# Decoder layer on one core: weights loaded by converting transfers, exactness check moved into the feed-forward, two buffers for q, k, v

**Trace summary.** One profiled execution on the slowest core, in us unless ns is written; L12 is line 12 of the kernel. 1 busy time (PEld: TensorE's weight loads), 2 busy tenths in 40 slices (PEclk: granted clock), 3 DMA queues, 4 the chain that ended last, 5 costly groups with the idle time before them and its releaser, 6 DMA issues.

```text
span 419.1 us, 5134 instructions
## 1 busy us (share of the span) xinstructions
PE 393.7 (94%) x1902; PEld 328.1 (78%) x1902; DVE 187.8 (45%) x375; ACT 186.6 (45%) x310; POOL 39.8 (10%) x59
## 2 busy tenths in 40 slices
PE   8997959589999999999999999999999999999991
PEld 4886748478888789888888898888888888888891
DVE  2349595887665531464322126361312373421134
ACT  1335556648797553454334236342524264242420
POOL 1005080530420000000000000010000000100002
PEclk9999697899999999999999999999999999999997
DMA  7817261233146300000100000001000000100001
GB/s 248 354 52 232 104 225 55 76 120 149 52 150 199 104 0 2 0 2 0 50 2 0 1 2 0 0 0 50 0 0 1 0 2 0 50 2 0 0 2 56
DMA packets 7673, 24.52 MB, mean 59 GB/s; under 512 B 1184, under 2 KB 1888, under 8 KB 7648
## 3 DMA queue, kind: packets, MB, share of 16 engines
q1 hardware_dynamic: 6576, 22.61, 15.3%
q10 hardware_dynamic: 1072, 1.59, 1.1%
HBM read 20.01 MB, written 2.10 MB: 53 GB/s over the span
## 4 chain that ended last, share of the span: by engine, by line
PE 75%; issue 6%; ACT 6%; DVE 4%; DMA 4%; POOL 3%; SPq 0%; POOLq 0%; DVEq 0%; ACTq 0%
PE ps L1071 47%; PE ps L1036 13%; PE ps L1103 7%; DMA wout<-in_wout 2%; DMA late_stage<-in_ffn_w 2%; PE ps L921 2%; PE ps L979 2%; POOL rstd L368 1%; ACT W L441 1%; PE ps L934 1%; PE ps L905 1%; ACT x L457 1%; POOL rstd L373 1%; DVE late_stage L622 1%; DVE stats L635 1%
## 5 line engine op out<-in xcount | busy, mean ns | idle before, releaser
L1071 PE MATMUL ps<-h_hi,W 128*128 128x512 f32 x512 | 199.6, 390 | 0.3 <-ACT W L441 0.3
L1071 PE MATMUL ps<-h_lo,W 128*128 128x512 f32 x512 | 199.2, 389 | 0.0
L747 DVE TENSOR_TENSOR h_lo<-hf,h_hi 128x512 fp32r<-128x512 f32 x96 | 63.7, 691 | 146.7 <-ACT h_hi L527 146.3
L1071 PEld LDWEIGHTS ps<-h_hi,W 128*128 128x128 f32 x512 | 96.1, 188 | 20.6 <-issue 0.7
L1071 PEld LDWEIGHTS ps<-h_lo,W 128*128 128x128 f32 x512 | 96.1, 188 | 19.8
L559 ACT ACTIVATE hf<-ps,scales 128x512 f32<-128x512 f32 x64 | 40.6, 686 | 117.0 <-PE ps L1071 116.9
L527 ACT CAST h_hi<-hf 128x512 fp32r<-128x512 f32 x96 | 56.1, 621 | 1.3 <-DVE hf L788 1.3
L1036 PE MATMUL ps<-xs_hi,W 128*128 128x512 f32 x128 | 50.6, 395 | 1.3 <-DVE res L694 1.3
L1036 PE MATMUL ps<-xs_lo,W 128*128 128x512 f32 x128 | 49.9, 390 | 0.0
L368 POOL TENSOR_TENSOR rstd<-mv,eps 128x4 f32<-128x4 f32 (+2 forms) x14 | 9.0, 645 | 341.4 <-DVE mv L640 341.4
L535 ACT ACTIVATE hf<-ps,scales 128x512 f32<-128x512 f32 x32 | 22.0, 689 | 38.7 <-PE ps L1036 38.7
(11 more groups left out here) (92 smaller groups left out, 302.2 us busy)
## 6 DMA issues: line engine op xcount, KB each, us to landing
stage<-in_ffn_w SPq DMA_DIRECT2D x8, 768.0 KB, 4.3
late_stage<-in_ffn_w SPq DMA_DIRECT2D x10, 512.0 KB, 3.9
x_all<-x SPq DMA_DIRECT2D x4, 512.0 KB, 4.0
xT<-in_x_feat SPq DMA_DIRECT2D x3, 512.0 KB, 5.2
xt<-in_x_tok SPq DMA_DIRECT2D x3, 512.0 KB, 3.9
layer_out<-fin SPq DMA_DIRECT2D x3, 512.0 KB, 2.6
wv<-in_wv SPq DMA_DIRECT2D x2, 512.0 KB, 7.4
wout<-in_wout SPq DMA_DIRECT2D x2, 512.0 KB, 9.4
```

The lines of the kernel that those rows point to most:

```text
L747: nc.vector.tensor_tensor(h[1][:, tile % FK, :], hf[tile % HF][:, :], h[0][:, tile % FK, :].bitcast(F32), ALU.subtract).then_inc(h_ready, 1)
L1071: mm = nc.tensor.matmul(bank(slot, b), W[:, c:c + P], h[part][:, k, :], start=(k == 0 and part == 0 and not finer), stop=(k == FK - 1 and ...
```

**Old kernel.**

- median time: 419.74 us (418.52 to 419.87)
- profiled execution, its own time: 421.0 us
- its span: 419.1 us
- PE busy: 393.7 us (94%)
- DVE busy: 187.8 us (45%)
- ACT busy: 186.6 us (45%)
- POOL busy: 39.8 us (10%)
- mean granted TensorE clock: 0.973
- first gate matmul (L1036): 82.99 us
- last matmul of the hidden layers ends, last chunk: 402.78 us

**Task.**

```python
# linear attention, causal, 64 wide
Q  = elu(x @ Wq.T) + 1 ; Kf = elu(x @ Wk.T) + 1 ; V = x @ Wv.T
out = einsum(Q, cumsum(Kf (x) V)) / (einsum(Q, cumsum(Kf)) + 1e-6)
x = layernorm(x + out @ Wo.T)
# cross attention, 16 heads; query i sees only keys j with j % 2048 == i:
# a row of the context where there is one, the mean of all values where there is none
x = layernorm(x + attended @ Wout + bout)
# feed-forward, hidden 1024, ternary weights with a scale for each output
h = silu(tlin(x, w1)) * tlin(x, w2)
h = gelu(tlin(h, h1)) ; h = gelu(tlin(h, h2))
x = layernorm(x + tlin(h, w3))
```

**Modification.**

- The staging buffers, ScalarE's rounding copies and the looks of the attention go. GpSimd's queue loads W in six pieces by transfers from float32 to float32r.
- The check is now that every weight is an integer of 8 bits. Its 32 looks are spread over all four feed-forward chunks, one behind each pair of hidden tiles: SP loads a 1408-column piece again, VectorE copies it to int8, and compares the two. Sum and flag come in the last chunk; TensorE makes the flag's matmul ahead of that chunk's output matmuls.
- Where the flag is set, the feed-forward is done again in float32 (before: with the rests of the weights).
- q, k, v have two buffers. x2 is written where it is kept. Loops over chunks are written out.

```diff
-EARLY = 2 * CHUNKS
-ECOLS = H2 // EARLY
-LATE = 10
-LCOLS = (WCOLS - H2) // LATE
+PIECES = [(W1, H1), (H1, H1 + FK * F // 2), (H1 + FK * F // 2, H2), (H2, H2 + FK * F // 2), (H2 + FK * F // 2, W3),
+          (W3, WCOLS)]
+LOOKS = 32
+LOOK_COLS = WCOLS // LOOKS
...
-                qT = sb("qT", [P, T])
-                kT = sb("kT", [P, T])
-                kv1 = sb("kv1", [P, TT, 2 * KH + 1])
+                qT = [sb(f"qT{i}", [P, T]) for i in range(2)]
+                kT = [sb(f"kT{i}", [P, T]) for i in range(2)]
+                kv1 = [sb(f"kv1_{i}", [P, TT, 2 * KH + 1]) for i in range(2)]
...
SP:
+            def load_look(i):
+                if i:
+                    sp.wait_ge(w_looked, i)
+                sp.dma_start(w_orig[:, :], ffn_w[:, i * LOOK_COLS:(i + 1) * LOOK_COLS]).then_inc(got_orig, 16)
...
POOL:
+            def load_weights(i):
+                c0, c1 = PIECES[i]
+                nc.gpsimd.dma_start(W[:, c0:c1], ffn_w[:, c0:c1]).then_inc(got_w[i], 16)
+            pool.wait_ge(got_wout[1], 16)
+            load_weights(0)
+            load_weights(1)
             pool.wait_ge(got_bout, 16)
             add_bias(0)
-            with pool.Fori(1, CHUNKS) as n:
+            load_weights(2)
+            for n in range(1, CHUNKS):
                 both_factors(n - 1)
                 add_bias(n)
+                load_weights(n + 2)
             both_factors(CHUNKS - 1)
...
ACT:
-            def round_piece(n, i):
-                act.wait_ge(got_stage[i], 16 * (n + 1))
-                nc.scalar.copy(W[:, bass.ds((2 * n + i) * ECOLS, ECOLS)], stage[i][:, :]).then_inc(w_rounded, 1)
...
             def chunk(n):
                 last = n == CHUNKS - 1
                 sum_ctx(n, LAST_KEYS if last else T, first=n == 0)
-                if step >= 2 and not last:
-                    second_norm(n - 2, first=step == 2)
-                act.wait_ge(elu_made, n + 1)
                 if not last:
                     qkv_parts(n + 1)
                 act.wait_ge(num_done, n + 1)
                 nc.scalar.copy(numT[0:KH + 1, :], numT_ps).then_inc(num_copied, 1)
                 if last:
                     act.wait_ge(x2T_copied, 3)
                     split_x_hi(0)
+                if n >= 2:
                     second_norm(n - 2)
-                if step >= 1:
+                if n >= 1:
                     first_norm(n - 1)
-                if not last:
-                    round_piece(n, 0)
...
DVE:
-            def look(g, source, c, cols):
-                dve.wait_ge(w_rounded, g + 1)
-                nc.vector.scalar_tensor_tensor(source[:, :], source[:, :], 1.0, W[:, bass.ds(c, cols)].bitcast(F32),
-                                               ALU.mult, ALU.not_equal,
-                                               accum_out=unequal[:, bass.ds(g, 1)]).then_inc(w_looked, 1)
+            def look(i):
+                dve.wait_ge(got_orig, 16 * (i + 1))
+                nc.vector.tensor_copy(w_int[:, :], w_orig[:, :]).then_inc(int_made, 1)
+                dve.wait_ge(int_made, i + 1)
+                nc.vector.scalar_tensor_tensor(w_orig[:, :], w_orig[:, :], 1.0, w_int[:, :], ALU.mult, ALU.not_equal,
+                                               accum_out=unequal[:, i:i + 1]).then_inc(w_looked, 1)
...
-            def chunk(n, step):
-                if step:
-                    look_early(n - 1, 0)
+            def chunk(n):
+                if n:
                     first_moments(n - 1)
-                    look_early(n - 1, 1)
-                dve.wait_ge(num_done, n + 1)
                 elu(n + 1)
...
in ffn, layer and j loops:
+                        look(2 * HID_SLOTS * n + HID_SLOTS * layer + j)
+                if last:
+                    dve.wait_ge(w_looked, LOOKS)
+                    nc.vector.tensor_reduce(unequal_sum[:, :], unequal[:, :], axis=AX.X, op=ALU.add).then_inc(weights_looked, 1)
...
PE, in ffn, ahead of the output matmuls:
+                if last:
+                    pe.wait_ge(weights_looked, 1)
+                    nc.tensor.matmul(flag_ps, unequal_sum[:, :], ones[:, :], start=True, stop=True).then_inc(flag_sum, 1)
                 for pair in range(OUT_SLOTS):
...
-            ffn(0, first=True)
-            with pe.Fori(1, CHUNKS - 1) as n:
-                ffn(n)
-            pe.wait_ge(weights_looked, 1)
-            nc.tensor.matmul(flag_ps, unequal_sum[:, :], ones[:, :], start=True, stop=True).then_inc(flag_sum, 1)
-            ffn(CHUNKS - 1)
+            for n in range(CHUNKS):
+                ffn(n, first=n == 0, last=n == CHUNKS - 1)
```

More of the change, by code:

```diff
@@ L111, in area @@
             return lambda name, shape, dt=F32: stack.enter_context(nc.sbuf_tensor(name, shape, dt))
+        fast = ctx.enter_context(ExitStack())
+        W = area(fast)("W", [P, WCOLS], F32R)
         with ExitStack() as attention:
@@ L149, in decoder_layer @@
             res2 = sb("res2", [P, TT, D])
-            x2 = sb("x2", [P, TT, D])
-            stage = [sb(f"stage{i}", [P, ECOLS]) for i in range(2)]
+            sb("above_res2", [P, IK * T])
             bout = sb("bout", [P, D])
@@ L160, in decoder_layer @@
             hf = [sb(f"hf{i}", [P, T]) for i in range(HF)]
[L161 to L164, removed]
+            w_orig = sb("w_orig", [P, LOOK_COLS])
+            w_int = sb("w_int", [P, LOOK_COLS], I8)
             fin = sb("fin", [P, TT, D])
@@ L167, in decoder_layer @@
             h2 = [sb(f"h2_{p}", [P, FK, T], F32R) for p in ("hi", "lo")]
+        fast.close()
+        with ExitStack() as any_weights:
+            sb = area(any_weights)
+            W_any = sb("W_any", [P, WCOLS])
+            x_any = sb("x_any", [P, DK, T])
+            ha = sb("ha", [P, FK, T])
+            hb = sb("hb", [P, FK, T])
+            fin_any = sb("fin_any", [P, TT, D])
         ps = ctx.enter_context(nc.psum_tensor("ps", [P, 8, 512], F32))
@@ L276, in _ @@
[L276 to L283, removed]
-            sp.wait_ge(res1_made, 2 * CHUNKS)
[L286 to L292, removed]
+                sp.dma_start(ctx_chunk[:, :, 0:cols], ctx_feat[:, :, n * T:n * T + cols]).then_inc(got_ctx, 16)
@@ L303, in _ @@
[L303 to L332, removed]
@@ L334, in _ @@
-            sp.wait_ge(flag_made, 1)
[L335 to L344, removed]
+                sp.dma_start(out[n, :, c0:c1], fin[:, c0 // D:c1 // D, :].rearrange("p t d -> p (t d)")).then_inc(stored, 16)
@@ new lines, in _ @@
+            for n in range(CHUNKS):
+                for i in range(2 * HID_SLOTS):
+                    load_look(2 * HID_SLOTS * n + i)
+                    if n and i == 2:
+                        store(n - 1, n, 0, TT * D)
+            for part, (t0, t1) in enumerate(LAST_PARTS):
+                store(CHUNKS - 1, CHUNKS + part, t0 * D, t1 * D)
+            sp.wait_ge(stored, 16 * STORES)
+            sp.wait_ge(flag_made, 1)
+            general = sp.value_load(flag[0:1, 0:1], min_val=0, max_val=1)
@@ L347, in _ @@
+            with sp.If(general > 0):
+                for i, (c0, c1) in enumerate(PIECES):
+                    sp.dma_start(W_any[:, c0:c1], ffn_w[:, c0:c1]).then_inc(got_any[i], 16)
+                for n in range(CHUNKS):
+                    sp.wait_ge(any_made, n + 1)
+                    sp.dma_start(out[n, :, :], fin_any[:, :, :].rearrange("p t d -> p (t d)")).then_inc(stored, 16)
+                sp.wait_ge(stored, 16 * (STORES + CHUNKS))
         @block.gpsimd
@@ L387, in both_factors @@
                 factors(1, n, 4 * n + 2)
+            def load_weights(i):
[4 more added lines that the diff above has]
+            load_weights(1)
             pool.wait_ge(got_bout, 16)
             add_bias(0)
-            with pool.Fori(1, CHUNKS) as n:
+            load_weights(2)
+            for n in range(1, CHUNKS):
                 both_factors(n - 1)
                 add_bias(n)
+                load_weights(n + 2)
             both_factors(CHUNKS - 1)
[L396 to L404, removed]
+            for n in range(CHUNKS - 1):
+                factors(2, n, 4 * CHUNKS + n)
+            for part, (t0, t1) in enumerate(LAST_PARTS):
+                n = CHUNKS - 1 + part
+                factors(2, n, 4 * CHUNKS + n, t0, t1)
             pool.wait_ge(flag_made, 1)
-            finer = pool.value_load(flag[0:1, 0:1], min_val=0, max_val=1)
-            with pool.If(finer > 0):
-                third_norms(STORES)
+            general = pool.value_load(flag[0:1, 0:1], min_val=0, max_val=1)
+            with pool.If(general > 0):
+                for n in range(STORES, STORES + CHUNKS):
+                    factors(2, n, 4 * CHUNKS + n)
         @block.scalar
@@ L473, in keep_x2T @@
                 for k in range(DK):
-                    c = nc.scalar.copy(x2T_all[:, k, bass.ds(n * T, T)], x2T_ps[k])
+                    c = nc.scalar.copy(x2T_all[:, k, n * T:(n + 1) * T], x2T_ps[k])
                 c.then_inc(x2T_copied, 1)
-            def chunk(n, step):
-                last = step == CHUNKS - 1
```

(194 more changed lines are left out.)

220 lines of the change are left out of this document (74 added, 146 removed).

**Estimate beforehand.** It took the attention (to 83 us) and the feed-forward, where PE runs without gaps to 402.8 us, to set the time: 419.7 - 7.5 (attention) + 6.7 (idle end) + 2.5 (clock) = 421.4 us, range 415 to 426.

**Effect.** Slower: a run takes 1.4% more time than it did.

The kernel after takes 424.85 us (median, 424.24 to 425.95), the kernel before 419.26 us on the same chip: a ratio of 1.0137, 95% interval 1.0108 to 1.0167, so 1.4% slower. The profiled execution has a span of 422.7 us.

A forecast was written before the change was run, and what follows sets the result against it.

The forecast's parts named there:

- The attention gains 7.5 us: Attention: without rounding copies on ACT and looks on DVE, its last residual was estimated to come 7.5 us earlier.
- The issue of a load: Attention: GpSimd issues a 2 MB load before each set of factors, put at 1.5 us against the gain.
- The sum: Whole kernel: 419.7 - 7.5 (attention) + 6.7 (idle TensorE at the end) + 2.5 (lower clock) = 421.4 us.
- In the middle of the feed-forward nothing moves: Feed-forward before its end: eight looks a chunk fit into DVE's 5.96 us idle beside each h_lo pair; no time change.
- The end loses 6.7 us of idle time and 2.5 us of clock: Last chunk: flag matmul awaits the 32nd look; output starts at 409.3 instead of 402.6, then restarts at the lower clock.
- The way to the other side: Strongest opposing case: attention gains 10 us, copy twice as fast, clock holds: 415.5 us; faster by over 0.3% given 0.3.

**Why the prediction was right in its range and wrong in two of its terms.**

**The main cause of the measured outcome** is that a gain in the attention, 8.45 us in the profiled pair and some 6.5 us by the medians, met two losses in the feed-forward. One is the last chunk's wait for the exactness check: its last look, in which VectorE compares a piece of the weights with its 8-bit copy, and then a small matmul that sums the counts into a flag and stood ahead of the output matmuls. With that matmul moved behind them the kernel took 418.36 us, level with 417.88 before, where the change as made took 424.85 against 419.26. The other is that hidden weights and hidden activations no longer begin at the same address modulo 128 bytes: realigned by 64 bytes of padding on top of that, it took 411.83 us against 418.36 before. The first loss is 6.4 us by the profile, of which the move gave 5.8 back; the second, from 1.0015 to 0.9851 of the time before, is about 6.9.

**The attention gains 7.5 us: right within about 1 us.** The gates went on at 80.41 us instead of 88.86, but the profiled execution of the kernel before was a long one: with nothing but padding added to that kernel they went on at 86.81. The mechanism forecast was that looks and rounding copies leave the path from moments to norm, and that GpSimd's small additions are no longer held up by VectorE. The traces bear the second out, GpSimd's first addition falling from 1.62 to 0.20 us where no look runs beside it. They agree with the Trainium skill, SBUF — State Buffer, section "SBUF: two separate sides": a VectorE instruction with two SBUF inputs and a GpSimd instruction that reads SBUF share a port pair, the one that starts first has it for its whole length, and the other waits. The 1.62 us beside a look of 1.73 us and the 1.21 us beside the 1.21 us of another such VectorE instruction are that wait. The issue of a load was put at 1.5 us and took 0.62, which is part of the gain. The sum had no term for the clock: in the attention TensorE ran at its lower level in three stretches before (0.50 of full speed from 42 to 46 us) and in one after; what that gave wasn't separated. That the second buffers for q, k, v add little was implied by leaving them out of the sum; with single buffers the gates went on at 80.80 us, within 1 us of every run with two. The looks and copies weren't put back one by one, and neither the loops written out nor ScalarE's new order of work was undone, so how the gain divides between them is open.

**"In the middle of the feed-forward nothing moves": wrong, and the step that failed.** The reason given was that the looks fit into VectorE's idle time; there they do, and TensorE waits for none of them until the end. But every hidden matmul went from 226.7 to 233.3 ns from start to start, at the full clock in both, 1.7 us in a stretch of 256 and 6.8 us in the four chunks. The prediction took a matmul's duration over from the kernel before although the change moved its operands: 96 bytes of padding in the kernel before were enough to give 59.74 us to a stretch instead of 58.03, and 424.28 us instead of 417.88, with no look, transfer or instruction changed.

**The end loses 6.7 us of idle time and 2.5 us of clock: right in mechanism, too large in size.** It was 6.38 us in all. (The rows that the idle time was worked out from give 409.2 and 402.78 us, so 6.4 and not 6.7.) The look's size was misread: 32 looks over the weights' 22,528 columns are 704 columns each, not the 1408 that the description of the change gives; copy and comparison took 1.4 us where 3 were assumed, and TensorE waited 4.96 us. The clock fell as forecast, to 0.55 of full speed in the first 3 us, and the 32 output matmuls took 5.36 us instead of 3.95: 1.4 us, not 2.5.

So 421.4 us came near 424.85, and inside a range of 415 to 426, with two errors that partly cancel, which is luck: an end priced nearly 3 us too high and a loss of nearly 7 us not seen. The way to the other side asked for a cheaper look, an attention gain of 10 us and a clock that holds; only the first came.

**What to carry to other kernels.**

A matmul's time taken over from an old trace holds only while its operands lie where they lay: when a change moves or resizes buffers, compare the time from start to start of the same matmuls first, and compare the operands' addresses with each other, not only each with a round number. A check whose answer is needed at the very end shouldn't stand ahead of work on an in-order engine: a look of 1.4 us cost 6.4, because the engine that waited for it also waited for the 3.1 us of work ahead of it on ScalarE and VectorE, in which it had run output matmuls before, and then ran 1.4 us longer at a lower clock. And where a gain was seen upstream but not in the total, a balance by stage from two chains of waits says at which stage it was spent; it also carries what sets these two executions apart, here about 2 us in the attention.

**What the runs showed of the hardware that wasn't expected.**

In these kernels a stream of 128x128 by 128x512 float32r matmuls, each with weights of its own, ran at 226.7 ns a matmul where the weights' tensor and the moving operand's begin at the same address modulo 128 bytes, and at 233.3 ns in the cases tried where they don't, both at the full clock. By addresses modulo 128 (weights, moving): fast at 0 and 0, 32 and 32, 96 and 96; slow at 32 and 96, 0 and 96, 32 and 0, 96 and 32. So neither operand need begin at a multiple of 64. The slow cases lie 64 or 96 bytes apart, modulo 128, from weights to moving operand; 32 wasn't tried. In all fast cases the two also agree modulo 256, which wasn't separated; what in the chip does it, no run shows. The output matmuls, where h is the weights' side and W moves 256 columns, took 7.54 to 7.84 us for 64 in all kernels and don't show it; the shorter times were even among the kernels whose hidden matmuls were slow.
